# New order tables for layers 1 to 3, without filler products on TensorE

## The chip, the cores and the metric

One Trainium2 chip (trn2), all 8 cores. Each core works on its own part and none waits for another. The time is the device time of the slowest core, in microseconds; a median of several runs is quoted.

## The reference

32 graphs with 512 nodes and 256 features go through four residual layers, each on `h = relu(layernorm(x))`:

```python
x = x + gcn(h, adj)     # layer 0: normalised adjacency, linear, batch norm over all graphs, relu
x = x + mha(h, adj)     # layer 1: 8 heads of 32, softmax over the neighbours, output projection
x = x + gin(h, adj)     # layer 2: sum over neighbours, linear to 1024, rmsnorm, silu, linear to 256
x = x + gat(h, adj)     # layer 3: 4 heads of 64, scores e_i + e_j, leaky relu, masked softmax
```

Layer 0's batch norm needs sums over all graphs; the other layers treat each graph by itself.

## The kernel before

Every core computes layer 0 for all 32 graphs (the first pass, up to about 350 us of the span), so that it has the batch norm's sums without talking to other cores. Then it does layers 1 to 3 for its own four graphs, g = 0 to 3 (the second pass, from about 365 us). The change touches the second pass alone.

The second pass is written as steps. A step is a small function of g that waits on semaphores, issues a few instructions of one engine and signals. The dictionary `ORDER` (lines 57 to 157) lists for each engine, and for the SyncE queue that issues the DMAs, the order in which the steps are issued. `second_pass` (L454) goes through the list and calls each step; what stands behind a step on an engine waits for it, though its own inputs may be there. Steps of different graphs and layers are woven into each other: while layer 1 of graph g runs, layer 2 of g-1 and layer 3 of g-2 fill in. The names:

- `p.x1`, `p.rstd`, `p.norm`: layer 1's input (batch norm applied, three VectorE passes over 128x1024 from L1217, then statistics) and its normalisation; `p.flip`, `p.flipc`, `p.flipl`: turning it and splitting it in high and low parts; `p.q0` to `p.v1` (L1502): the projections, each as three products; `p.sort...` on SyncE: moving q and k by heads.
- `a.nat0` to `a.nat7` (L1668, four products each) and `a.max` (L1289, two reductions each): the scores' row maxima. `a.shift`, `a.shiftc`, `a.putshift` (L1681, L903, L611) turn them and put them beside q.
- `a.scores` (L1693), `a.exp` (L871), `a.mask` on GpSimd (L758) and `a.vmask` on VectorE (L1278), `a.values` (L1707), `a.headc`, `a.div`, `a.wo`: layer 1's eight heads, in pairs. The mask needs `a.edges0` and `a.edges1` (L1242), made from adjacency halves that `a.load0` and `a.load1` (L558) bring.
- `b.load`, `b.edges` (L1336), `b.eye` (L1345), `b.agg` (L1737), `b.hid` (L1502), `b.sumsq`, `b.sum`, `b.scale`, `b.tanh`, `b.silu`, `b.out2` (L1781): layer 2. `b.prepare` (L1203 and on) sets up weights once, in g=0.
- `b.flip3`, `b.e` (L1812), `b.vt`, `b.v30`, `b.v31` (L1802), `h.spread`, `h.prob` (L1448), `h.values` (L1848), `h.head`, `h.store`: layer 3.
- `w.first:n` and `w.last:n` (`keep_warm`, L1854 to 1861): n filler products of 128x512 whose result nobody reads. `w.first` writes to `bank[2]`, which is not in use until layer 3 of g=0; `w.last` to a half of `pair[1]` once layer 1 of g=3 is done with it. There are 210 and 128 of them, in 40 and 20 places of TensorE's order.

```python
for _ in range(n):
    nc.tensor.matmul(into, sel3[:, 0, :], sel3[:, :, :].rearrange("p h n -> p (h n)"), start=True, stop=True)
```

Of the kernel before, what the change touches and what calls it, by code (L numbers as in the profile page):

```python
# [69 lines left out]
a.scores31:1 a.values10:1 b.hid7:0 a.scores41:1 w.first:1 a.scores50:1 a.values11:1 w.first:5 b.sum:0 a.scores60:1  # L70
a.scores51:1 a.values20:1 w.first:1 a.values21:1 w.first:4 a.scores70:1 a.scores61:1 b.spread:0 p.flip:2 a.scores71:1
w.first:5 a.values30:1 a.values31:1 p.q0:2 p.q1:2 p.k0:2 p.k1:2 p.v0:2 p.v1:2 w.first:5 a.nat0:2 b.out20:0 a.nat1:2
b.out21:0 a.nat2:2 b.out22:0 a.nat3:2 b.out23:0 a.nat4:2 a.wo0:1 a.wo1:1 w.first:4 a.nat5:2 b.flip30:0 b.flip31:0
a.nat6:2 b.e:0 a.nat7:2 b.agg0:1 a.shift:2 b.agg1:1 b.vt:0 a.scores01:2 a.scores00:2 b.v30:0 b.hid0:1 a.scores10:2
b.hid1:1 b.hid2:1 a.scores11:2 b.v31:0 a.values00:2 a.scores20:2 h.spread0:0 a.values01:2 a.scores30:2 a.scores21:2
h.values00:0 a.scores31:2 a.scores40:2 h.values01:0 b.hid3:1 h.spread1:0 a.values10:2 a.values11:2 a.scores50:2
a.scores41:2 b.hid4:1 b.hid5:1 a.scores51:2 h.values10:0 a.scores60:2 h.values11:0 a.values20:2 b.hid6:1 h.spread2:0
a.scores70:2 b.hid7:1 a.values21:2 a.scores61:2 p.flip:3 b.sum:1 a.scores71:2 h.values20:0 b.spread:1 h.values21:0
p.q0:3 p.k0:3 a.values30:2 h.spread3:0 p.q1:3 p.k1:3 a.values31:2 h.values30:0 p.v0:3 p.v1:3 h.values31:0 a.nat0:3
b.out20:1 a.nat1:3 b.out21:1 a.nat2:3 b.out22:1 a.nat3:3 b.out23:1 a.wo0:2 a.nat4:3 a.wo1:2 a.nat5:3 b.flip30:1  # L80
b.flip31:1 b.e:1 a.nat6:3 b.agg0:2 b.vt:1 a.nat7:3 b.agg1:2 a.shift:3 b.v30:1 b.hid1:2 a.scores00:3 a.scores01:3
b.v31:1 a.scores10:3 b.hid0:2 h.spread0:1 b.hid3:2 a.scores20:3 b.hid2:2 a.scores11:3 h.values00:1 a.values00:3
b.hid4:2 b.hid5:2 a.scores30:3 a.scores21:3 a.values01:3 a.scores40:3 b.hid6:2 h.values01:1 a.scores31:3 a.values10:3
h.spread1:1 a.values11:3 a.scores41:3 a.scores50:3 b.hid7:2 h.values10:1 h.values11:1 b.sum:2 a.scores51:3 h.spread2:1
a.values20:3 a.scores60:3 a.scores61:3 b.spread:2 a.scores70:3 a.values21:3 h.values20:1 h.values21:1 a.scores71:3
a.values30:3 h.spread3:1 a.values31:3 w.last:3 h.values30:1 h.values31:1 b.out20:2 b.out21:2 b.out22:2 b.out23:2
w.last:4 a.wo1:3 a.wo0:3 w.last:9 b.flip30:2 w.last:3 b.flip31:2 w.last:3 b.e:2 b.agg0:3 b.vt:2 b.agg1:3 b.v30:2
b.hid0:3 b.v31:2 b.hid1:3 h.spread0:2 b.hid2:3 b.hid3:3 w.last:1 h.values00:2 h.values01:2 b.hid5:3 h.spread1:2
b.hid4:3 b.hid7:3 b.hid6:3 h.values10:2 h.values11:2 w.last:3 b.sum:3 h.spread2:2 w.last:4 b.spread:3 w.last:3
# [12 lines left out]
a.vmask5:1 a.div0:1 b.scale0:0 a.vmask6:1 a.vmask7:1 p.flipl:2 b.scale1:0 b.silu0:0 b.silu1:0 b.scale2:0 p.qlow:2
b.scale3:0 b.silu2:0 p.klow:2 b.silu3:0 a.max00:2 a.max01:2 a.div1:1 a.max11:2 a.max10:2 a.max20:2 b.x30:0 a.max21:2
a.max30:2 a.max31:2 b.x31:0 b.stats3:0 a.max41:2 a.max40:2 a.xmid0:1 a.xmid1:1 a.max50:2 a.max51:2 b.stats:1 a.max60:2
a.max61:2 a.max70:2 a.max71:2 a.edges0:2 b.factors:0 b.vcol:0 b.aggl0:1 b.aggl1:1 b.low:0 a.edges1:2 b.v3c0:0
a.vmask0:2 p.x1:3 b.v3c1:0 a.vmask1:2 h.prob0:0 h.head0:0 a.vmask2:2 a.vmask3:2 h.prob1:0 h.head1:0 a.div0:2
a.vmask4:2 a.vmask5:2 h.prob2:0 a.vmask6:2 b.ms:1 p.flipl:3 a.vmask7:2 b.scale0:1 b.scale1:1 b.scale2:1 b.scale3:1
h.head2:0 b.silu0:1 b.silu1:1 h.prob3:0 p.qlow:3 b.silu2:1 b.edges:1 b.silu3:1 p.klow:3 a.max00:3 a.max01:3 h.head3:0
a.max11:3 a.max10:3 a.div1:2 a.max20:3 b.x30:1 a.max21:3 a.edges0:3 a.max30:3 a.max31:3 b.x31:1 b.stats3:1 a.max41:3
a.max40:3 a.max50:3 a.xmid1:2 a.xmid0:2 b.stats:2 b.eye:2 a.max51:3 b.factors:1 a.max60:3 a.max61:3 a.max70:3  # L110
a.max71:3 b.vcol:1 b.aggl0:2 b.aggl1:2 b.v3c0:1 b.v3c1:1 b.low:1 h.prob0:1 a.edges1:3 a.vmask0:3 a.vmask1:3 a.vmask2:3
h.head0:1 a.vmask3:3 h.prob1:1 a.div0:3 h.head1:1 b.ms:2 a.vmask4:3 h.prob2:1 a.vmask5:3 b.scale0:2 b.scale1:2
b.scale2:2 b.silu0:2 b.scale3:2 a.vmask6:3 h.head2:1 a.vmask7:3 h.prob3:1 b.silu1:2 b.silu2:2 b.silu3:2 h.head3:1
b.edges:2 b.x30:2 a.div1:3 b.x31:2 b.stats3:2 b.eye:3 a.xmid1:3 a.xmid0:3 b.stats:3 b.factors:2 b.low:2 b.vcol:2
b.aggl0:3 b.aggl1:3 b.v3c0:2 b.v3c1:2 h.prob0:2 h.head0:2 h.prob1:2 h.head1:2 b.ms:3 h.prob2:2 b.scale0:3 b.scale1:3
# [1794 lines left out]
```

## Time and profile before

| | us |
|---|---|
| median of 3 runs | 928.64 (925.93 to 941.9) |
| the profiled execution | 925.23 |
| its span, slowest core (core 5) | 923.4 |
| spans of the 8 cores | 918.6 to 923.4 |
| mean granted TensorE clock, per core | 0.963 to 0.967 |
| busy: TensorE / VectorE / ScalarE / GpSimd | 828.3 / 641.4 / 469.2 / 379.1 |

PE is TensorE's products, PEld its weight loads, DVE VectorE, ACT ScalarE, POOL GpSimd, SPq SyncE's DMA issues. Times in rows are us from the start of the span. A clock of 1.00 is 2.4 GHz and 0.50 is 1.2 GHz. Products overlap in the pipeline, so the length of a group is from its first start to its last end. L and a number is a line of the kernel.

### The profile page before, as it was taken

To read this page: it belongs to the slowest core of one execution; us is meant where nothing else is said; L and a number is where in the kernel's file an instruction comes from. 1 tells how busy PE (TensorE), PEld (TensorE's weight loads), DVE (VectorE), ACT (ScalarE), POOL (GpSimd) and SP (SyncE) were. 2 spreads that over 40 slices of the span, in tenths; PEclk is the share of its full clock that TensorE was granted. 3 is DMA by queue.
4 is the path that set the end of the run, shared out by engine and by line. 5 is a ranking of instruction groups with operands and counts; after the bars stand their busy time and mean duration, and the time that the engine had idled before them with its cause. 6 is when DMAs were issued, how large, how long until landed. Compare 5 with 4: busy or idle time off the path is not lost.

```text
span 923.4 us, 13769 instructions; the slowest of 8 cores (918.6 to 923.4 us)
## 1 busy us (share of the span) xinstructions
PE 828.3 (90%) x4923; PEld 674.1 (73%) x4923; DVE 641.4 (69%) x1275; ACT 469.2 (51%) x842; POOL 379.1 (41%) x438
## 2 busy tenths in 40 slices
...
GB/s 222 160 160 248 245 204 139 181 185 160 176 190 160 206 46 1 57 171 1 1 113 94 47 1 15 144 70 1 1 58 193 2 1 1 68 1 1 23 0 23
DMA packets 55427, 87.08 MB, mean 94 GB/s; under 512 B 4896, under 2 KB 26272, under 8 KB 55360
## 3 DMA queue, kind: packets, MB, share of 16 engines
...
q8 instruction: 39, 0.64, 0.3%
...
## 4 chain that ended last, share of the span: by engine, by line
PE 64%; DVE 18%; issue 5%; POOL 4%; ACT 4%; DMA 3%; SPq 2%; DVEq 0%; POOLq 0%; ACTq 0%
PE pair L1527 17%; PE obank L1538 5%; PE bank L1781 5%; PE bank L1848 5%; PE obank L1707 4%; PE pair L1502 4%; PE bank L1502 3%; PE bank L1861 3%; DVE minus_max L1289 3%; PE bank L1538 2%; PE bank L1512 2%; PE bank L1737 2%; DVE pT L1278 2%; PE pair L1693 2%; PE bank L1567 2%
## 5 line engine op out<-in xcount | busy, mean ns | idle before, releaser
L758 POOL TENSOR_TENSOR pT<-pT,node_edge 128x1024 f32<-128x1024 f32 x32 | 75.3, 2359 | 137.3 <-ACT pT L871 137.1
L1527 PE MATMUL pair<-wqkv_s,q_parts 128*128 128x258 f32 x768 | 99.4, 290 | 2.2 <-DVE wqkv_s L1073 2.2
L1527 PEld LDWEIGHTS pair<-wqkv_s,q_parts 128*128 128x128 f32 x768 | 96.5, 195 | 2.3 <-issue 2.3
L1527 PE MATMUL pair<-w_room,k_parts 128*128 128x258 f32 x768 | 96.8, 285 | 0.0
L840 ACT ACTIVATE y_s<-pair,diag 128x257 f32<-128x257 f32 x128 | 56.8, 467 | 77.8 <-PE pair L1527 77.2
L871 ACT ACTIVATE pT<-pair 128x1024 f32<-128x1024 f32 x64 | 64.2, 1025 | 62.4 <-PE pair L1693 43.2
L1527 PEld LDWEIGHTS pair<-w_room,k_parts 128*128 128x128 f32 x768 | 93.9, 190 | 0.0
L1289 DVE TENSOR_REDUCE minus_max<-pair 128x2 f32<-128x1024 f32 x64 | 75.5, 1217 | 19.1 <-PE pair L1668 19.0
L1707 PE MATMUL obank<-pT,v 128*64 128x512 f32 x256 | 64.8, 633 | 21.1 <-DVE pT L1278 16.7
L1538 PE MATMUL obank<-y_s 128*128 128x258 f32 x256 | 78.9, 390 | 0.0
L663 POOL TENSOR_TENSOR diag<-diag,minus_half 128x8 f32<-128x8 f32 x32 | 60.3, 1885 | 37.1 <-DVE diag L1058 31.0
L1278 DVE TENSOR_TENSOR pT<-pT,node_edge 128x1024 f32<-128x1024 f32 x32 | 50.2, 1580 | 32.2 <-ACT pT L871 32.1
L808 ACT ACTIVATE b_at<-hid,diag 128x256 f32<-128x256 f32 x128 | 66.2, 590 | 7.9 <-POOL diag L717 7.9
L1861 PE MATMUL bank<-sel 128*128 128x512 f32 x210 | 60.6, 423 | 0.0
L1781 PE MATMUL bank<-w_s,hid 128*128 128x256 f32 x256 | 57.9, 383 | 0.0
L1707 PEld LDWEIGHTS obank<-pT,v 128*64 128x64 f32 x256 | 16.6, 141 | 54.2 <-issue 24.6
L1848 PEld LDWEIGHTS bank<-v,p3T 128*128 128x128 f32 x448 | 52.3, 192 | 4.7 <-DVE p3T L1448 3.1
L675 POOL TENSOR_TENSOR d_ve<-d_mv,minus_one 128x4 f32<-128x4 f32 x4 | 1.7, 428 | 129.1 <-DVE d_mv L1028 129.1
L1036 DVE BATCH_NORM_STATS2 diag<-hid 128x6 f32<-128x256 f32 x128 | 44.8, 413 | 13.5 <-DMA hid<-in_x 13.5
L1538 PEld LDWEIGHTS bank<-y_s 128*128 128x128 f32 x256 | 48.5, 190 | 7.1
L1781 PEld LDWEIGHTS bank<-w_s,hid 128*128 128x128 f32 x256 | 47.8, 190 | 8.1 <-issue 1.7
L1848 PE MATMUL bank<-v,p3T 128*128 128x65 f32 x448 | 52.7, 274 | 0.6 <-DVE p3T L1448 0.6
...
## 6 DMA issues: line engine op xcount, KB each, us to landing
...
```

The costliest lines, as they stand in the source:

```text
L758: nc.gpsimd.tensor_tensor(half, half, node_edge[:, 0:2, :], ALU.mult).then_inc(a_masked[0].sem, 1)
L808: i = nc.scalar.activation(c_hs[:, t, :], c_x[g % ABUF][:, t, :], ACT.Relu, bias=c_shift[:, g % 2, t:t + 1], scale=c_scale[:, g % 2, t:t + 1])
L871: nc.scalar.activation(dst, pair[p][:, :, :], func, **more).then_inc(a_copied[p].sem, 1)
L1278: nc.vector.tensor_tensor(half, half, node_edge[:, 2:4, :], ALU.mult).then_inc(a_masked[1].sem, 1)
L1289: nc.vector.tensor_reduce(minus_max[:, t * H1 + 2 * two_heads:t * H1 + 2 * two_heads + 2], pair[p][:, :, :], AX.X, ALU.max, negate=True).t ...
L1502: i = nc.tensor.matmul(dst, a(x, k), b(y, k), start=k == 0 and n == 0, stop=k == K - 1 and n == len(PRODUCTS) - 1)
L1527: i = nc.tensor.matmul(agg_sum[t], c_parts[g % 2][:, a, k, t * P:(t + 1) * P], c_hs_parts[g % 2][:, b, k, :], start=k == 0 and n == 0, sto ...
L1538: i = nc.tensor.matmul(gram[k], y[:, k * P:(k + 1) * P], y[:, k * P:YC], start=g == 0 and t == 0, stop=g == G - 1 and t == T - 1)
L1707: last = nc.tensor.matmul(obank[2 * DH1 * i:2 * DH1 * (i + 1), :], two_heads[:, DH1 * i:DH1 * (i + 2)], pT[:, i, k, :], start=k == 0, stop ...
L1781: i = nc.tensor.matmul(dst[:, (t % 2) * D:(t % 2 + 1) * D], hid[:, k, t * P:(t + 1) * P], w2_s[:, k, :], start=k == 0, stop=k == KH - 1)
L1848: i = nc.tensor.matmul(dst[:, t * w:(t + 1) * w], probs[:, k, t * P:(t + 1) * P], v3[:, k * H3 + h, :], start=k == 0, stop=k == T - 1)
L1861: nc.tensor.matmul(into, sel3[:, 0, :], sel3[:, :, :].rearrange("p h n -> p (h n)"), start=True, stop=True)
```

## The change

All five order tables are replaced, and the tensor table has no `w.first` and no `w.last` left. The steps are the same ones, each once per graph; their contents are the same but for two waits. Parts of the tables, before and after:

```diff
     "tensor": """
-p.flip:0 w.first:7 p.q0:0 p.q1:0 p.k0:0 p.k1:0 p.v0:0 p.v1:0 w.first:5 a.nat0:0 w.first:8 a.nat1:0 w.first:10 a.nat2:0
-w.first:8 a.nat3:0 w.first:8 a.nat4:0 w.first:10 a.nat5:0 w.first:8 a.nat6:0 w.first:8 a.nat7:0 w.first:8 a.shift:0
...
+ p.flip:0 p.q0:0 p.q1:0 p.k0:0 p.k1:0 p.v0:0 p.v1:0 a.nat0:0 a.nat1:0
+ a.nat2:0 a.nat3:0 a.nat4:0 a.nat5:0 a.nat6:0 a.nat7:0
...
-p.q1:1 p.k0:1 p.k1:1 p.v0:1 p.v1:1 a.wo0:0 a.nat0:1 a.wo1:0 w.first:2 a.nat1:1 w.first:15 a.nat2:1 w.first:8 a.nat3:1
-b.agg0:0 a.nat4:1 b.agg1:0 w.first:2 a.nat5:1 w.first:8 a.nat6:1 b.hid0:0 w.first:2 a.nat7:1 b.hid1:0 w.first:3
...
+p.k1:1 a.wo0:0 a.wo1:0 p.v0:1 p.v1:1 a.nat0:1 a.nat1:1 a.nat2:1 b.agg0:0 a.nat3:1
+b.agg1:0 a.nat4:1 a.nat5:1 b.hid0:0 b.hid1:0 a.nat6:1 b.hid2:0 b.hid3:0 a.nat7:1 b.hid5:0
...
-b.out21:3 w.last:26 b.flip30:3 w.last:2 b.flip31:3 w.last:3 b.e:3 w.last:15 b.vt:3 w.last:2 b.v30:3 h.spread1:3
-w.last:3 b.v31:3 w.last:4 h.spread0:3 w.last:11 h.values00:3 h.values01:3 h.values10:3 h.spread2:3 h.values11:3
...
+b.out23:3 b.out21:3 b.flip30:3 b.flip31:3 b.e:3 b.vt:3 b.v30:3 b.v31:3
+ h.spread0:3 h.spread1:3 h.values00:3 h.values01:3 h.values10:3 h.spread2:3 h.values11:3
...
     "vector": """
...
-p.x1:0 a.edges0:0 p.flipl:0 p.qlow:0 a.edges1:0 p.klow:0 a.max00:0 a.max01:0 a.max11:0 a.max10:0 a.max20:0 a.max21:0
+p.x1:0 p.flipl:0 a.edges0:0 p.qlow:0 p.klow:0 a.max00:0 a.max01:0 a.max10:0 a.max11:0 a.max20:0 a.max21:0 a.max30:0
+a.max31:0 a.max41:0 a.max40:0 a.edges1:0 a.max50:0 a.max51:0 a.max61:0 a.max60:0 a.max70:0 a.max71:0 p.x1:1 a.vmask0:0
...
-a.edges0:1 a.max30:1 a.max31:1 a.max41:1 b.aggl0:0 a.edges1:1 a.max40:1 a.max50:1 a.max51:1 b.aggl1:0 a.max60:1
-a.max61:1 a.max70:1 a.max71:1 a.vmask0:1 a.vmask1:1 b.edges:0 p.x1:2 a.vmask2:1 b.eye:1 a.vmask3:1 b.ms:0 a.vmask4:1
...
+a.max20:1 a.edges1:1 a.max31:1 b.aggl0:0 a.max30:1 a.max40:1 a.max41:1 b.aggl1:0 a.max50:1 a.max51:1 b.edges:0
+a.max61:1 a.max60:1 a.max71:1 a.max70:1 p.x1:2 a.vmask0:1 a.vmask1:1 a.vmask2:1 a.vmask3:1 a.vmask4:1 a.vmask5:1
+b.ms:0 a.div0:1 b.scale0:0 b.scale1:0 b.scale2:0 p.flipl:2 a.vmask6:1 a.vmask7:1 b.silu0:0 b.silu1:0 b.scale3:0
...
+a.max21:2 a.max20:2 b.eye:1 b.x31:0 b.stats3:0 a.xmid0:1 a.max31:2 a.xmid1:1 a.max30:2 b.stats:1 a.max40:2 a.max41:2
...
     "sync": """
...
-p.sortkh:1 p.sortkl:1 p.sortqh:1 p.sortql:1 a.load:2 a.load1:1 a.putshift:1 b.load:1 p.sortkh:2 p.sortkl:2 a.load0:2
...
+p.sortkh:1 p.sortkl:1 p.sortqh:1 a.load1:1 p.sortql:1 a.load0:2 a.load:2 b.load:1 a.putshift:1 a.load1:2 p.sortkh:2
...
@@ a_wo(q), TensorE @@
-                    if q == 0:
-                        pe.wait_ge(*a_divided.upto(g, K))
+                    pe.wait_ge(*a_divided.upto(g, K))
@@ b_hid(t), TensorE @@
-                    if t == 0:
+                    if t < 2:
                         for j in range(K):
```

In places the new table issues `b.hid1` ahead of `b.hid0`. In the second pass of g=1 `a.edges0:1` stands ahead of `p.flipl:1`, before the maxima. `b.prepare:0` keeps its place behind `a.vmask3:0`.

## Rows read from the trace of the kernel before

**Rows 1.** Windows by stage of the slowest core (length, busy per engine, clock, DMA).

```profile
470.00:567.00 97.00, 78.30 (x343) 49.05 (x342) 64.97 (x68) 41.35 (x60) 42.68 (x26) 0.89 0.24 60
567.00:786.00 219.00, 205.71 (x1070) 145.52 (x1069) 166.19 (x271) 112.57 (x165) 75.99 (x56) 0.97 0.21 51
...
843.00:861.00 18.00, 17.45 (x113) 14.55 (x113) 16.82 (x35) 5.24 (x8) 1.89 (x2) 1.00 0.00 1
```

**Rows 2.** Instructions of the fillers' line: count, min/median/max ns, first and last start, form.

```profile
L1861 PE MATMUL bank<-sel x210: 387/393/795, 377.4 to 598.5; 128*128 128x512 f32 x105
L1861 PE MATMUL pair<-sel x128: 387/393/791, 782.6 to 910.7; 128*128 128x512 f32 x128
```

**Rows 3.** Windows of 1 us on TensorE: length, busy, granted clock, DMA share, GB/s.

```profile
353.00:354.00 1.00, 0.43 (x4) 1.00 0.00 0
...
357.00:358.00 1.00, 0.00 (x0) 0.50 0.00 0
...
376.00:377.00 1.00, 1.00 (x6) 0.50 0.00 0
...
381.00:382.00 1.00, 1.00 (x6) 1.00 0.07 16
```

**Rows 4.** Timeline, max stage of g=0: start, length, engine, operands, idle before and releaser.

```profile
396.36 0.51 PE L1668 MATMUL pair<-high_parts 32*128 32x512 f32 x4
...
396.79 2.09 PE L1861 MATMUL bank<-sel 128*128 128x512 f32 x8
396.89 2.36 DVE L1289 TENSOR_REDUCE minus_max<-pair 128x2 f32<-128x1024 f32 x2 [0.64 <-PE pair L1668]
```

**Rows 5.** Timeline: b.e and b.v3 at a clock of 0.5.

```profile
713.54 3.75 PE L1812 MATMUL bank<-p3T,att_w 128*128 128x512 f32 x4 [0.78 <-ACT p3T L935]
...
619.15 3.54 PE L1802 MATMUL bank<-w_s,p3T 128*128 128x256 f32 x8
```

**Rows 6.** Timeline, tail of g=3.

```profile
883.08 0.66 PE L1492 MATMUL bank<-ident,p3T 128*128 128x128 f32 x4 [1.65 <-ACT p3T L788]
...
885.86 1.96 PE L1812 MATMUL bank<-p3T,att_w 128*128 128x512 f32 x4
...
892.67 1.99 PE L1802 MATMUL bank<-w_s,p3T 128*128 128x256 f32 x8
...
901.61 3.79 PE L1848 MATMUL bank<-v,p3T 128*128 128x65 f32 x32 [0.28 <-DVE p3T L1448]
```

**Rows 7.** Timeline, head stage of g=1: VectorE's edges and b.eye, the values behind them.

```profile
521.00 2.30 DVE L1336 TENSOR_SCALAR edge<-b_at 128x2048 uint8<-128x2048 f32 x1
...
535.25 6.87 DVE L1345 SCALAR_TENSOR_TENSOR w_s<-ident,eps_s,b_at 128x128 f32<-128x128 f32 x4
...
543.31 3.68 PE L1707 MATMUL obank<-pT,v 128*64 128x512 f32 x8 [7.95 <-DVE pT L1278]
```

**Rows 8.** Waits of TensorE, 470 to 570 us (total, times, longest); timeline of the same stage.

```profile
PE obank L1707 <- DVE pT L1278: 9.2, 2, 7.9
...
PE obank L1707 <- POOL pT L758: 1.8, 1, 1.8
...
516.47 4.60 DVE L1278 TENSOR_TENSOR pT<-pT,node_edge 128x1024 f32<-128x1024 f32 x2 [8.52 <-ACT pT L871]
...
521.13 1.94 PE L1707 MATMUL obank<-pT,v 128*64 128x512 f32 x8 [1.27 <-DVE pT L1278]
```

**Rows 9.** Timeline, max stage of g=1: the adjacency DMA, who waits, the step at half clock.

```profile
477.91 5.95 SPq L592 DMA_DIRECT2D q_parts<-high_parts  x8
...
487.53 0.43 SPq L558 DMA_DIRECT2D a_at<-in_adjT  x1
...
495.35 0.69 DVE L1242 TENSOR_SCALAR node_edge<-a_at 128x1024 bf16<-128x1024 f32 x1 [4.52 <-DMA a_at<-in_adjT]
...
497.28 0.80 PE L1668 MATMUL pair<-high_parts 32*128 32x512 f32 x4 [4.20 <-issue]
498.11 2.36 DVE L1289 TENSOR_REDUCE minus_max<-pair 128x2 f32<-128x1024 f32 x2 [0.93 <-PE pair L1668]
```

More of the change, by code:

```diff
@@ L70 @@
[L70 to L89, printed above, removed]
@@ new lines @@
+a.shift:1 a.scores00:1 a.scores01:1 a.scores10:1 b.hid4:0 a.scores20:1 a.scores11:1 a.values00:1
+a.scores21:1 a.values01:1 a.scores30:1 b.hid6:0 b.hid7:0 a.scores31:1 a.scores40:1 a.values10:1 a.values11:1
+a.scores50:1 a.scores41:1 a.scores60:1 a.scores51:1 a.values20:1 b.sum:0 a.scores61:1 a.scores70:1
+a.values21:1 b.spread:0 a.scores71:1 p.flip:2 a.values30:1 p.q0:2 p.q1:2 a.values31:1 p.k0:2 p.k1:2 p.v0:2
+p.v1:2 b.out20:0 a.nat0:2 b.out21:0 a.nat1:2 b.out22:0 a.nat2:2 b.out23:0 a.wo0:1 a.nat3:2 a.wo1:1 b.flip30:0 a.nat4:2
@@ new lines @@
+b.flip31:0 b.e:0 a.nat5:2 b.agg0:1 a.nat6:2 b.agg1:1 b.vt:0 a.nat7:2 b.v30:0 a.shift:2 b.hid0:1 a.scores00:2
+a.scores01:2 b.hid1:1 b.v31:0 a.scores10:2 b.hid3:1 h.spread0:0 a.scores20:2 a.scores11:2 b.hid2:1 a.values00:2
+a.values01:2 h.values00:0 a.scores30:2 a.scores21:2 h.values01:0 a.scores40:2 a.scores31:2 b.hid5:1 a.values10:2
+b.hid4:1 h.spread1:0 a.scores41:2 a.values11:2 a.scores50:2 b.hid7:1 h.values10:0 a.scores60:2 h.values11:0
+a.scores51:2 b.hid6:1 h.spread2:0 a.scores61:2 a.values20:2 a.values21:2 a.scores70:2 b.sum:1 h.values20:0
@@ new lines @@
+h.values21:0 b.spread:1 p.flip:3 a.scores71:2 h.spread3:0 a.values30:2 p.q0:3 a.values31:2 p.q1:3 p.k0:3 p.k1:3 p.v0:3
+p.v1:3 h.values30:0 h.values31:0 a.nat0:3 b.out20:1 a.nat1:3 b.out21:1 a.nat2:3 b.out22:1 b.out23:1 a.wo0:2 a.nat3:3
+a.wo1:2 a.nat4:3 b.flip30:1 b.flip31:1 b.e:1 a.nat5:3 b.agg0:2 a.nat6:3 b.agg1:2 b.vt:1 a.nat7:3 b.v30:1 b.hid0:2
+b.hid1:2 a.shift:3 b.v31:1 a.scores00:3 b.hid2:2 h.spread0:1 a.scores01:3 a.scores10:3 b.hid3:2 a.scores20:3 b.hid4:2
+a.scores11:3 b.hid5:2 a.values00:3 a.scores21:3 a.values01:3 a.scores30:3 h.values00:1 h.values01:1 b.hid6:2
@@ new lines @@
+a.scores31:3 h.spread1:1 b.hid7:2 a.scores40:3 a.scores41:3 a.values10:3 a.values11:3 a.scores50:3 h.values10:1
+h.values11:1 b.sum:2 a.scores51:3 h.spread2:1 a.scores60:3 b.spread:2 a.values20:3 a.values21:3 a.scores70:3
+a.scores61:3 h.values20:1 h.values21:1 h.spread3:1 a.scores71:3 a.values30:3 h.values30:1 h.values31:1 b.out22:2
+a.values31:3 b.out20:2 b.out23:2 b.out21:2 a.wo0:3 a.wo1:3 b.flip30:2 b.flip31:2
+b.e:2 b.agg0:3 b.vt:2 b.agg1:3 b.v30:2 b.hid1:3 b.v31:2 b.hid0:3 h.spread0:2 b.hid3:3 b.hid2:3 b.hid5:3 h.values00:2
@@ L102 @@
[L102 to L115, printed above, removed]
+p.x1:0 p.flipl:0 a.edges0:0 p.qlow:0 p.klow:0 a.max00:0 a.max01:0 a.max10:0 a.max11:0 a.max20:0 a.max21:0 a.max30:0
@@ new lines @@
+a.max31:0 a.max41:0 a.max40:0 a.edges1:0 a.max50:0 a.max51:0 a.max61:0 a.max60:0 a.max70:0 a.max71:0 p.x1:1 a.vmask0:0
+a.vmask1:0 a.vmask2:0 a.vmask3:0 b.prepare:0 a.vmask4:0 a.vmask5:0 a.div0:0 a.vmask6:0 a.vmask7:0 a.edges0:1 p.flipl:1
+b.eye:0 a.div1:0 p.qlow:1 p.klow:1 a.xmid1:0 a.xmid0:0 b.stats:0 a.max01:1 a.max00:1 a.max10:1 a.max11:1 a.max21:1
+a.max20:1 a.edges1:1 a.max31:1 b.aggl0:0 a.max30:1 a.max40:1 a.max41:1 b.aggl1:0 a.max50:1 a.max51:1 b.edges:0
+a.max61:1 a.max60:1 a.max71:1 a.max70:1 p.x1:2 a.vmask0:1 a.vmask1:1 a.vmask2:1 a.vmask3:1 a.vmask4:1 a.vmask5:1
@@ new lines @@
+b.ms:0 a.div0:1 b.scale0:0 b.scale1:0 b.scale2:0 p.flipl:2 a.vmask6:1 a.vmask7:1 b.silu0:0 b.silu1:0 b.scale3:0
+p.qlow:2 b.silu2:0 b.silu3:0 a.div1:1 p.klow:2 a.edges0:2 a.max00:2 a.max01:2 a.max11:2 a.max10:2 b.x30:0 a.edges1:2
+a.max21:2 a.max20:2 b.eye:1 b.x31:0 b.stats3:0 a.xmid0:1 a.max31:2 a.xmid1:1 a.max30:2 b.stats:1 a.max40:2 a.max41:2
+a.max50:2 a.max51:2 b.factors:0 a.max60:2 a.max61:2 b.aggl0:1 b.vcol:0 a.max71:2 a.max70:2 b.aggl1:1 b.low:0 b.v3c0:0
+a.vmask0:2 b.v3c1:0 h.prob0:0 a.vmask1:2 p.x1:3 a.vmask2:2 h.head0:0 a.vmask3:2 h.prob1:0 a.vmask4:2 h.head1:0
@@ new lines @@
+a.vmask5:2 h.prob2:0 a.div0:2 b.ms:1 a.vmask6:2 h.head2:0 b.scale0:1 b.scale1:1 p.flipl:3 a.vmask7:2 b.scale2:1
+b.silu0:1 b.scale3:1 b.silu1:1 p.qlow:3 h.prob3:0 p.klow:3 b.silu2:1 b.silu3:1 a.max01:3 a.max00:3 h.head3:0 a.max11:3
+a.max10:3 a.div1:2 b.x30:1 a.max21:3 a.edges0:3 a.max20:3 b.edges:1 b.x31:1 b.stats3:1 a.max30:3 a.xmid1:2 a.xmid0:2
+a.max31:3 b.stats:2 a.max41:3 a.max40:3 b.eye:2 a.max50:3 a.max51:3 b.factors:1 a.max61:3 a.max60:3 b.vcol:1 b.aggl0:2
+b.aggl1:2 a.max70:3 a.max71:3 a.edges1:3 b.v3c0:1 b.v3c1:1 b.low:1 h.prob0:1 a.vmask0:3 a.vmask1:3 h.head0:1
@@ L116 @@
+a.vmask2:3 a.vmask3:3 h.prob1:1 a.vmask4:3 h.head1:1 b.ms:2 a.div0:3 a.vmask5:3 h.prob2:1 b.scale0:2 b.scale1:2
+b.scale2:2 b.silu0:2 h.head2:1 b.scale3:2 h.prob3:1 b.silu1:2 b.silu2:2 b.silu3:2 a.vmask6:3 a.vmask7:3 h.head3:1
+b.edges:2 b.eye:3 b.x31:2 a.div1:3 b.x30:2 b.stats3:2 a.xmid0:3 a.xmid1:3 b.stats:3 b.factors:2 b.vcol:2 b.aggl0:3
+b.aggl1:3 b.v3c0:2 b.low:2 b.v3c1:2 h.prob0:2 h.head0:2 h.prob1:2 h.head1:2 b.ms:3 h.prob2:2 b.scale0:3 b.scale1:3
 b.scale2:3 b.scale3:3 h.head2:2 b.silu0:3 h.prob3:2 b.silu1:3 b.silu2:3 b.silu3:3 h.head3:2 b.x31:3 b.x30:3 b.stats3:3
-b.edges:3 b.factors:3 b.vcol:3 b.low:3 b.v3c0:3 b.v3c1:3 h.prob0:3 h.prob1:3 h.head0:3 h.prob2:3 h.head1:3 h.prob3:3
+b.factors:3 b.vcol:3 b.v3c0:3 b.low:3 b.edges:3 b.v3c1:3 h.prob0:3 h.prob1:3 h.head0:3 h.prob2:3 h.head1:3 h.prob3:3
```

68 lines of the change are left out of this document (32 added, 36 removed).

## The prediction

> **What bounds the kernel now.** Four views, in this order. The windows by stage [rows 1]: from 567 us on TensorE is busy 205.7 of 219 us, so there its own work is the bound; in 470 to 567 us it is busy only 78.3 of 97 us, at a mean clock of 0.89, and other engines set the pace; at 843 to 861 us VectorE is nearly as busy as TensorE. The clock is 0.97 and 1.00 there. The view of the fillers' line [rows 2]: 210 and then 128 filler products, the first from 377.4 us, the last at 910.7 us. They lie in g=0, g=1 and the tail of g=3; from 598.5 to 782.6 us there are none. So the change has two parts of opposite sign: the clock loses its cover in the first 100 us of the second pass and in the last 80, and the order tables move what the engines wait for. The waits of 470 to 570 us and the timeline there say what the tables can win; one-microsecond windows and stretches at 1.2 GHz price the clock.
>
> **What the fillers do.** In windows of 1 us [rows 3] the clock still reads 1.00 (2.4 GHz) at 353 us, as TensorE falls idle, 0.50 (1.2 GHz) at 357, and is 1.00 again at 381, within 5 us of when continuous work began at 376. In the max stage of g=0 (a.nat and a.max) [rows 4] one step is four products, eight to ten fillers, two reductions; VectorE waits 0.64 us per step for the products and reduces for 2.36 us, and the fillers lie beside the reductions. They hold the clock and delay nothing here: the eight from 396.79 us end at 398.88, the reductions at 399.25. I give 1 us in all of g=0 for fillers that run over elsewhere.
>
> **Prices at 1.2 GHz** [rows 5]: four products of b.e take 3.75 us against 1.96 in the tail [rows 6], eight of b.v3 3.54 against 1.99, half of a.values 3.68 [rows 7] against 1.94 [rows 8].
>
> **Without fillers, g=0.** (1) The first products start at about 380 us as now, but the clock was raised by seven fillers ahead of them; now it rises up to 5 us into them, 3.5 taken. They run back to back, so half of that is lost: +1.8 us. (2) The max stage then has 0.5 us of products in 3 us. I take the clock to fall in it. The price stands in g=1, where the same step ran at 1.2 GHz [rows 9]: products 0.80 us instead of 0.51, VectorE's wait 0.93 instead of 0.64. Seven steps by 0.29 are +2.0 us. (3) a.edges1:0 moves from under the projections into this stage, where VectorE is the bound: 0.69 us a piece [rows 9], +0.7. (4) The turn of the shifts and the first two scores at half clock: +0.8, an estimate from the ratio above. (5) In the head stage each pair of heads has 3.9 us of values products in a chain of about 8 us (values, exp, two masks on GpSimd, values). Without fillers TensorE is busy about two thirds of the time. The row of g=1 with 78.3 of 97 us busy holds 0.89 with long gaps in it, so I expect the clock up for most and two of the eight values groups at half: 2 x 1.74 = +3.5. Bounds: 0, and all eight, +14. (6) Run-over fillers gone: -1. Sum for g=0: **+7.8 us**. The stall by b.prepare in that stage stays, since its place is the same.
>
> **New tables, g=1.** What goes: (a) VectorE waits 4.52 us for a.edges0/1's adjacency DMA, issued at 487.53 us, behind the sorts and a.load:2; TensorE is idle as long and goes on at 1.2 GHz [rows 9]. Now a.load1:1 stands ahead of p.sortql:1 and a.load:2. TensorE's idle time there, about 4.2 us, and some 1.8 us of half-clock work go: -6. (b) In the head stage b.edges:0, p.x1:2 and b.eye:1 hold VectorE from 521.00 us, b.eye alone 6.87 us [rows 7], and the masks behind them keep TensorE waiting 9.2 us in two waits, 7.9 the longer [rows 8]; the values after it ran at half clock, +1.7, and a further 1.8 us was a wait for GpSimd's masks. In the new table b.edges:0 and p.x1:2 stand ahead of a.vmask0:1, where VectorE now waits 8.52 us for the first exponentials [rows 8], and b.eye:1 goes behind the maxima of g=2. -12.7. What comes: a.edges1:1 now stands after six maxima, and its DMA can be issued only behind p.sortqh:1, whose eight issues end at about 484 us [rows 9]; six us to land make 490, and VectorE reaches it at about 485; half of that is under b.agg: +2.5. b.edges:0 among the maxima: 2.3 us with contention, +1.5. Three max steps before b.agg0 let the clock fall into it: +2. One more dip: +1. b.scale0 to 2 ahead of p.flipl:2: +1.5. Sum for g=1: -18.7 + 8.5 = **-10.2 us**, between -18.7 (nothing comes) and 0 (the stall only moves).
>
> **Middle, 567 to 843 us.** TensorE is the bound and its products are the same; new order within it: **-1 us**, between -4 and +4, since all idle time on TensorE there is 13.3 us in 219 and a new stall would be seen at once.
>
> **843 to 876 us.** VectorE and the gate chain set the pace; 31 fillers go. The clock may fall and the 64 products of b.out2:3, back to back, then begin at half: **+1.5 us** (0 to +3).
>
> **Tail, from 876 us** [rows 6]. TensorE is idle from the end of b.out2 to 883.08 us but for fillers, so it starts at 1.2 GHz: the two turns +0.6, b.e +1.8, b.vt +0.3, b.v30 +1.6, part of b.v31 +0.7; from this 1.6 us go, by which fillers now hold b.v31 back (it starts at once instead). First probabilities: +3.4. Then TensorE is idle under the first of them and values of head 0 (3.79 us now) run partly at half: +1.9. **+5.3 us** (bounds +1 and +14, the latter with every product there at half). The two added waits (a_wo, b_hid) come behind waits that already hold their predecessors; both are over by then: 0. SyncE: a.putshift:1 now stands behind b.load:1, which waits for b.edges:0; that is done before the last maxima, so 0, up to +3 if its 1 MB is in the way.
>
> **Sum:** 7.8 - 10.2 - 1 + 1.5 + 5.3 = +3.4 us. The profiled execution took 925.2 us (span 923.4): 928.6. The median of the runs is 928.6, 3.4 above it; on that basis **932 us**. A measurement of this kernel tells about 2% (18.6 us) from no change.
>
> **Rivals.** *A, slower: the clock stays down in the head stages.* In g=0 every values group stays at 1.2 GHz: +14 instead of +3.5; g=1, where hidden products fill in, +4 more, the tail +4. Sum 3.4 + 10.5 + 4 + 4 = +22, **950 us**. For it: nothing else holds the clock in g=0, and it fell soon after 353 us. Against: at half clock the same products take twice the time, so TensorE is nearly always busy, and busy stretches have always raised it. It decides once more than six of the eight groups run at half. The same skill page, section HAM oscillation, says that a kernel pays the transition at every gap and not once; that is this case in its words. *B, faster: the tables win more.* g=1 gives its whole -18.7, the middle -4, g=0 costs only 4, the tail 3: -14.2 with the 1.5 of b.out2, **914 us**. For it: the waits there are long and named; against: each moved piece needs its time somewhere. *C: the stalls only move.* p.x1 or the edges wait for their DMAs in the new place, g=1 gives nothing: 3.4 + 10.2 = +13.6, **942 us**. For it: the table of before has such unseen waits, the new one may.
>
> **How the numbers follow.** Forecast 0.50 (own range 924 to 940), C 0.18, A 0.18, B 0.14. The low end takes in most of B, the high end A's middle: 914 to 950. Slower by over 2% (947.2) is A's upper two thirds and C's edge: 0.16. Faster by over 2% (910) is B's tail: 0.06. Same: 0.78.
>
> **What would show it.** Right: clock 0.5 in the max stage of g=0 with steps of 3.3 us instead of 3.04; head stage of g=0 3 to 4 us longer; TensorE's wait for pT <- DVE in g=1 under 4 us; b.e in the tail 3.7 us. Wrong: head stage of g=0 at 0.5 throughout (A), a wait for a DMA at a.edges1:1 over 6 us (C), the clock at 1.0 in the max stage (B).

## The result and the profile after

The changed kernel takes 943.87 us (median of 4 runs, 940.63 to 947.26). On the same chip the kernel before took 925.93 to 928.64 us. The ratio is 1.0176, with a 95% interval of 1.0126 to 1.0225: 1.8% slower, and the interval reaches over the 2% that the prediction names as the border. The forecast was 932 us, its own range 924 to 940, and most likely no change that can be told. In several of the runs below the cores of one die ran at a lower clock throughout; those times are left out, and where the profiled run was one of them, a core of the other die is read.

The profiled execution took 943.24 us. From the page of its profile, the line of the span and, in 40 slices, the busy share of TensorE and VectorE and the granted clock:

```profile
span 941.5 us, 13080 instructions; the slowest of 8 cores (932.1 to 941.5 us)
...
PE   0999999999999992538877899899989988998577
...
DVE  3677788887887735476567478776876595354243
...
PEclk9999999999999995756888879899989999886765
```

The clock is low in two places: where the second pass starts (slices 16 to 19), and in the last six slices, from about 800 us. The windows by stage (length, busy per engine with its count, clock, DMA), after and then before:

```profile
377.00:470.00 93.00, 57.93 (x206) 28.75 (x207) 55.32 (x72) 33.15 (x43) 20.68 (x12) 0.69 0.28 68
470.00:567.00 97.00, 79.27 (x335) 49.58 (x334) 63.12 (x79) 50.55 (x73) 37.99 (x26) 0.84 0.25 66
567.00:776.00 209.00, 194.43 (x1010) 136.69 (x1009) 159.97 (x262) 103.67 (x152) 79.10 (x56) 0.95 0.22 51
776.00:861.00 85.00, 75.20 (x363) 61.38 (x363) 43.19 (x97) 26.79 (x44) 15.45 (x17) 0.82 0.06 19
877.00:941.00 64.00, 42.09 (x166) 35.57 (x164) 23.92 (x57) 6.16 (x10) 1.56 (x4) 0.60 0.03 9
```

```profile
776.00:861.00 85.00, 82.86 (x456) 65.90 (x456) 52.40 (x116) 31.86 (x52) 15.53 (x17) 1.00 0.07 19
877.00:923.00 46.00, 39.11 (x232) 31.83 (x230) 22.39 (x55) 6.15 (x10) 2.45 (x4) 1.00 0.04 12
```

The mean clock of a stage does not tell its loss, though. I read that from milestones, the end of the same group of products in both traces, in us from the start of the span (core 5 before, core 7 after):

| end of | before | after | shift |
|---|---|---|---|
| maxima of g=0 | 414.4 | 417.0 | +2.5 |
| a.values of g=0 | 463.0 | 466.0 | +3.0 |
| a.scores of g=1 | 562.6 | 552.6 | -10.0 |
| b.out2 of g=2 | 801.0 | 792.7 | -8.3 |
| h.values of g=2 | 861.5 | 861.4 | -0.1 |
| b.out2 of g=3 | 875.5 | 877.3 | +1.8 |
| start of g=3's probabilities | 898.8 | 904.3 | +5.4 |
| the span | 923.4 | 941.5 | +18.1 |

So the tables win 10 us, and 8 of them still stand at 800 us. Then 10 are lost by 877, and 16 more by the end. The table compares one core with one core, and the cores of one kernel differ by up to 9 us (932.1 to 941.5). Counted from each core's first product of the second pass, the medians of the eight cores shift by +2.1 at the end of g=0's values, -9.6 at the end of g=1's scores and +15.1 at the end of the last products. What a stage takes is alike on all cores: from the end of b.out2 of g=2 to that of g=3 74.5 us before and 84 to 85 after, from g=3's first values product to its last 17.3 before and 29.9 after. The timeline of TensorE shows how. Columns: start, length, instruction and operands, count, in brackets the idle time before and who ended it.

```profile
842.25 7.09 PE L1846 MATMUL bank<-v,p3T 128*128 128x65 f32 x32
...
854.35 7.09 PE L1846 MATMUL bank<-v,p3T 128*128 128x65 f32 x32 [2.98 <-DVE p3T L1447]
861.23 16.08 PE L1779 MATMUL bank<-w_s,hid 128*128 128x256 f32 x64
884.01 1.11 PE L1491 MATMUL bank<-ident,p3T 128*128 128x128 f32 x4 [6.70 <-ACT p3T L787]
...
887.71 3.75 PE L1810 MATMUL bank<-p3T,att_w 128*128 128x512 f32 x4 [0.78 <-ACT p3T L934]
...
896.77 3.33 PE L1800 MATMUL bank<-w_s,p3T 128*128 128x256 f32 x8 [0.44 <-DVE v L1415]
900.89 1.99 PE L1800 MATMUL bank<-w_s,p3T 128*128 128x256 f32 x8 [0.78 <-DVE v L1433]
...
907.04 7.09 PE L1846 MATMUL bank<-v,p3T 128*128 128x65 f32 x32 [2.58 <-DVE p3T L1447]
...
923.21 6.92 PE L1846 MATMUL bank<-v,p3T 128*128 128x65 f32 x32
929.93 7.03 PE L1846 MATMUL pair<-v,pT 128*128 128x65 f32 x32
```

A group of 32 values products of layer 3 (records of the trace, which has each of the program's 64 values products per graph twice) takes 7.0 us; in the tail of before it takes 3.79 [rows 6]. The last four groups run from 907 to 937 us with one gap, of 1.26 us ahead of 922.64 us, and all of them at 1.2 GHz. The clock was up before them and fell while TensorE waited 2.58 us for the first probabilities, as the windows of 1 us show. Other work brings the clock back: b.v3 does (3.33 us, then 1.99), and b.out2 does too. Windows on TensorE alone, ahead of h.values of g=3 (1 us), in them and in b.out2 of g=3 (2 us):

```profile
905.00:906.00 1.00, 0.00 (x0) 1.00 0.00 0
...
907.00:908.00 1.00, 0.96 (x5) 0.50 0.00 0
...
916.00:918.00 2.00, 2.00 (x11) 0.50 0.00 0
```

```profile
862.00:864.00 2.00, 2.00 (x6) 0.50 0.25 86
866.00:868.00 2.00, 2.00 (x11) 1.00 0.00 0
```

TensorE is busy 2.00 of 2.00 us in all three of the longer ones. What the other engines made it wait for in 470 to 570 us (total, times, longest), where before had 9.2 us for VectorE's masks [rows 8], and VectorE at the adjacency DMA, where it had waited 4.52 us [rows 9]:

```profile
PE pair L1667 <- DVE minus_max L1288: 7.6, 3, 2.5
...
PE obank L1706 <- DVE pT L1277: 0.4, 1, 0.4
```

```profile
492.23 0.69 DVE L1241 TENSOR_SCALAR node_edge<-a_at 128x1024 bf16<-128x1024 f32 x1 [3.62 <-DMA a_at<-in_adjT]
```

### The profile page after: what moved, and what is told of

The parts are those of the page before. It is cut to its first block, busy times and chain, and to the rows that moved or that the text cites. A ratio compares the mean times of both kernels' runs of the same rounds, so it can differ in the third digit from the quotient of the medians.

```text
span 941.5 us, 13080 instructions; the slowest of 8 cores (932.1 to 941.5 us)
## 1 busy us (share of the span) xinstructions
PE 798.3 (85%) x4585; PEld 646.4 (69%) x4585; DVE 624.1 (66%) x1275; ACT 469.5 (50%) x842; POOL 377.3 (40%) x438
## 4 chain that ended last, share of the span: by engine, by line
PE 71%; DVE 9%; ACT 6%; issue 5%; POOL 3%; DMA 3%; SPq 2%; DVEq 0%; POOLq 0%; ACTq 0%
PE pair L1526 19%; PE obank L1706 6%; PE obank L1537 6%; PE bank L1846 5%; PE bank L1779 5%; PE pair L1501 4%; PE bank L1501 4%; PE bank L1735 3%; DVE minus_max L1288 3%; PE bank L1537 3%; PE bank L1511 3%; PE pair L1692 2%; ACT pT L870 2%; PE pair L1667 2%; PE bank L1810 2%
## 5 line engine op out<-in xcount | busy, mean ns | idle before, releaser
L757 POOL TENSOR_TENSOR pT<-pT,node_edge 128x1024 f32<-128x1024 f32 x32 | 71.9, 2252 | 123.8 <-ACT pT L870 123.8
L1706 PE MATMUL obank<-pT,v 128*64 128x512 f32 x256 | 72.2, 698 | 6.1 <-ACT rden L926 4.9
L1846 PEld LDWEIGHTS bank<-v,p3T 128*128 128x128 f32 x448 | 65.1, 232 | 10.4 <-DVE p3T L1447 7.3
L1846 PE MATMUL bank<-v,p3T 128*128 128x65 f32 x448 | 65.8, 316 | 5.6 <-DVE p3T L1447 5.6
L1692 PE MATMUL pair<-q_parts,k_parts 97*128 97x512 f32 x128 | 47.0, 474 | 17.0 <-issue 8.7
L1779 PE MATMUL bank<-w_s,hid 128*128 128x256 f32 x256 | 59.8, 392 | 0.0
L1501 PE MATMUL bank<-hT,w_room 128*128 128x512 f32 x192 | 53.0, 419 | 1.0 <-ACT hsq L945 0.9
```

The costliest lines, as they stand in the source:

```text
L757: nc.gpsimd.tensor_tensor(half, half, node_edge[:, 0:2, :], ALU.mult).then_inc(a_masked[0].sem, 1)
L1501: i = nc.tensor.matmul(dst, a(x, k), b(y, k), start=k == 0 and n == 0, stop=k == K - 1 and n == len(PRODUCTS) - 1)
L1692: i = nc.tensor.matmul(dst[:, b, :], k_parts[0:ROW_SHIFT + 1, h, k * P:(k + 1) * P], q_parts[0:ROW_SHIFT + 1, h, :], start=True, stop=True)
L1706: last = nc.tensor.matmul(obank[2 * DH1 * i:2 * DH1 * (i + 1), :], two_heads[:, DH1 * i:DH1 * (i + 2)], pT[:, i, k, :], start=k == 0, stop ...
L1779: i = nc.tensor.matmul(dst[:, (t % 2) * D:(t % 2 + 1) * D], hid[:, k, t * P:(t + 1) * P], w2_s[:, k, :], start=k == 0, stop=k == KH - 1)
L1846: i = nc.tensor.matmul(dst[:, t * w:(t + 1) * w], probs[:, k, t * P:(t + 1) * P], v3[:, k * H3 + h, :], start=k == 0, stop=k == T - 1)
```

## The experiments

The theory after the result: the tables give what was forecast; the fillers' removal costs about 28 us, nearly all behind 776 us, because layer 3's values products don't bring the clock back once it has fallen. The rival: the new order of the last 160 us is worse by itself, whatever the clock.

**The two halves apart.** First the old tables with all `w.` steps deleted:

```diff
-p.flip:0 w.first:7 p.q0:0 p.q1:0 ...
+p.flip:0 p.q0:0 p.q1:0 ...
```

> The old order tables with all 338 fillers taken out, nothing else. Theory CLOCK (the loss is the missing fillers, above all in the heads of layer 3 after 840 us, where 65-column products at 1.2 GHz do not bring the clock back; the new tables win 8 to 12 us in g=1): 952 to 957 us, the last head stage of g=3 from first probabilities to the end about 33 us long instead of 20, and the 9 us of waits for pT by VectorE in g=1 still there. Theory TABLE (the new tables' order in the tail costs the time, the fillers little): 928 to 934 us.

958.13 and 963.49 us, somewhat more than the 952 to 957 expected; TensorE's wait for VectorE's masks in g=1 is there again, 9.8 us in all (core 0). Against before, g=1's scores end at +0.4 us, b.out2 of g=2 at +1.9, h.values of g=2 at +10.1 and the span at +28.6 (952.0, core 0). With the old tables too, what the fillers up to 800 us are worth is about 2 us on this core (4 by the medians of the eight cores, at b.out2 of g=2), and the loss has the same place as in the changed kernel. Its tail (core 0) shows the same lengths:

```profile
918.30 6.37 PE L1848 MATMUL bank<-v,p3T 128*128 128x65 f32 x32 [2.82 <-DVE p3T L1448]
...
940.47 7.03 PE L1848 MATMUL pair<-v,pT 128*128 128x65 f32 x32
```

Then the new tables with the old fillers back, each ahead of the step that it stood ahead of: all of them, the 128 `w.last` alone, the 210 `w.first` alone, and all but four.

```diff
- h.spread0:3 h.spread1:3 h.values00:3 ...
+ w.last:4 h.spread0:3 h.spread1:3 w.last:11 h.values00:3 ...
```

> The new tables with the old fillers put back, each ahead of the step it stood ahead of. Theory CLOCK: the tail from the end of b.out2:3 to the end is 48 us again instead of 64 and 776 to 861 us loses some 8 to 10 us, while the 8 to 12 us won in g=1 stay: 914 to 920 us, faster than both kernels. Theory TABLE: 936 to 942 us.

933.58 and 937.60 us; on die 0 the spans are 908.8 to 912.6 us. In the new order the four `w.first` ahead of `a.nat5:2` write to the bank that `b.flip3` and `b.e` of g=0 then use; in this kernel and in the one with the 210 `w.first` alone layer 3 of g=0 is computed from other values.

> The new tables with only the 128 w.last fillers (after layer 1 of g=3). CLOCK: nearly all of the loss comes back, 918 to 922 us; the head stage of g=0 still at 1.2 GHz in part and 2 to 4 us longer. TABLE: 940 us or more.

916.23, 916.58 and 918.70 us: below both kernels (before took 925.93 and 928.64 us beside the changed kernel, 933.14 and 943.64 us beside this one, for which no interval is given). The span ends at 914.4 us, 9.0 before that of before: the 10 us of the tables, nearly all kept to the end. Its last groups (core 1):

```profile
889.85 2.68 PE L1859 MATMUL pair<-sel 128*128 128x512 f32 x11
892.60 3.79 PE L1846 MATMUL bank<-v,p3T 128*128 128x65 f32 x32
...
902.67 3.68 PE L1846 MATMUL bank<-v,p3T 128*128 128x65 f32 x32
906.18 3.74 PE L1846 MATMUL pair<-v,pT 128*128 128x65 f32 x32
```

> The new tables with only the 210 w.first fillers (g=0 and g=1). CLOCK: 3 to 5 us come back in g=0 and g=1, none in the tail: 938 to 941 us, the tail still 64 us long. My recorded forecast had priced g=0 at 7.8 us: then 936. TABLE: as the changed kernel, 943 us.

941.47, 944.50 and 948.36 us, as the changed kernel without any filler (940.63 to 947.26). By the medians of the eight cores, from the start of the second pass, g=0's values end 4.5 us earlier than in the changed kernel, g=1's scores 1.0 us earlier, and the start of b.out2 of g=2 shows no gain (397.9 against 397.0). So what these 210 fillers win in g=0 is gone by g=2.

> The new tables with both kinds of fillers, 206 w.first and 128 w.last (the four w.first ahead of a.nat5:2 are left out, since b.flip30:0 has by then taken their PSUM bank in the new order). CLOCK: 914 to 918 us, 8 to 12 below the kernel before. If w.first is worth nothing on the new tables: as e3_after_last, 917 to 919.

916.54 and 918.24 us, no less than with `w.last` alone: `w.first` wins nothing here that the time shows. The rival that the new order of the tail is worse falls: with the clock held it is 9 us ahead all the way.

**Which of the `w.last`.** Of the 128, only the 54 in the two head stages (31 with g=2's heads, 23 with g=3's):

```diff
-h.values20:2 h.values21:2 h.spread3:2 h.values30:2 ...
+w.last:3 h.values20:2 h.values21:2 w.last:8 h.spread3:2 w.last:13 h.values30:2 ...
```

> The new tables with only 54 w.last fillers, those that stand in the head stages of layer 3 for g=2 and g=3 (from b.sum:3 on to h.values30:2, and from h.spread0:3 on). CLOCK: these are where the loss lies: of the 28 us between the changed kernel and e3_after_last some 20 come back, 922 to 926 us; b.e:3 stays at 1.2 GHz (3.75 us). Rival BEGINNING (what matters is that the clock is up as b.out2 and b.e begin): 938 or more.

924.60 us at the lowest; spans on die 0 915.0 to 921.1 us, against 932.1 to 941.5 in the changed kernel. So 54 fillers bring back about 20 of the 28 us, with b.e of g=3 still at 3.75 us. Each stage by itself:

> The changed kernel with 23 w.last fillers, only in g=3's head stage at the very end: 4 ahead of h.spread0:3, 11 ahead of h.values00:3, 8 ahead of h.spread3:3. All steps run. Theory (TensorE's clock falls under the probabilities of the last graph and the 128x65 values products don't raise it again, and what this costs is simply their half speed, one stage at a time): the four groups of 32 values products take 3.8 us each instead of 7.0, the end comes 12 to 14 us earlier than in the changed kernel, 929 to 932. In the run with the 11 alone two of the four were at full speed. Rival (the fillers are needed in both head stages, since what is won at the very end depends on how the stage before went): less than 8 us won.

931.13 and 931.15 us, 12 below the changed kernel, as the theory has it. All four groups of g=3 are back to full speed (core 7, span 929.4 us):

```profile
904.78 2.66 PE L1859 MATMUL pair<-sel 128*128 128x512 f32 x11
907.53 3.79 PE L1846 MATMUL bank<-v,p3T 128*128 128x65 f32 x32
...
914.93 2.09 PE L1859 MATMUL pair<-sel 128*128 128x512 f32 x8
...
917.59 3.68 PE L1846 MATMUL bank<-v,p3T 128*128 128x65 f32 x32
921.11 3.74 PE L1846 MATMUL pair<-v,pT 128*128 128x65 f32 x32
```

> The changed kernel with 31 w.last fillers, only in the stage where g=2's heads and g=3's layer 2 run (776 to 861 us): 3 ahead of b.sum:3, 4 of b.spread:3, 3 of h.values20:2, 8 of h.spread3:2, 13 of h.values30:2. All steps run. Theory (the same clock loss, 8 to 12 us of it, sits in this stage): h.values of g=2 end 8 to 12 us before the changed kernel's 861.4 us, the tail after that is as in the changed kernel, with the values groups at 7 us, and the time is 932 to 936. With the run that fills g=3's stage alone the two savings add up to the one of the run with both sets (20 to 24 us in spans). Rival (layer 3 of g=3 at the end absorbs the gain or starts at a lower clock): under 5 us won.

932.88 us at the lowest, median 937.02 (up to 941.70), ratio to before 1.0102 (1.0054 to 1.0150). The stage from 776 us is at a clock of 0.96, both later values groups of g=2 take 3.79 us, and the tail has its 7 us groups as before (core 3):

```profile
776.00:861.00 85.00, 79.89 (x420) 64.56 (x417) 41.04 (x95) 26.86 (x44) 15.42 (x17) 0.96 0.08 25
```

```profile
846.83 3.79 PE L1846 MATMUL bank<-v,p3T 128*128 128x65 f32 x32 [0.31 <-DVE p3T L1447]
...
917.60 7.03 PE L1846 MATMUL pair<-v,pT 128*128 128x65 f32 x32
```

h.values of g=2 end at 850.6 us here and at 861.4 in the changed kernel, but 4.6 of these 10.8 us stand between the two cores already at the start of b.out2 of g=2 (772.0 and 776.6), ahead of the first filler. The lengths tell what the fillers bring. From the end of b.out2 of g=2 to that of g=3 it is 76.4 us with the 31 fillers and 84.6 without: 8.1 us, 6.2 of them from the second values group to the fourth and 2.0 in b.out2, which takes 14.07 us instead of 16.08. The values of g=3 take 17.3 us with the 23 fillers and 29.9 without: 12.6 us. Their sum, 20.7, stands beside the kernel with both sets, where the two lengths are 76.6 and 17.3 us (core 3), 20.6 us less than in the changed kernel. Each stage pays its own loss.

**How the clock falls and what brings it back.** Only the eleven fillers ahead of `h.values00:3`:

> The new tables with one group of 11 fillers, under the first probabilities of g=3. If values products back to back hold the clock at 2.4 GHz once it is up: both halves of head 0 in 3.7 us, the tail 8 to 12 us shorter, 932 to 936 us. If they let it fall: head 0 starts fast, the later heads run at 1.2 GHz (7 us each), the tail 2 to 4 us shorter, 940 us.

936.86, 938.25 and 941.51 us; ratio to before 1.0047 (0.9888 to 1.0206), which alone says nothing. The trace does (core 3); g=3's values take 24.1 us in it, 5.9 less than in the changed kernel, between the two outcomes that I had named:

```profile
903.75 2.66 PE L1859 MATMUL pair<-sel 128*128 128x512 f32 x11
906.50 3.79 PE L1846 MATMUL bank<-v,p3T 128*128 128x65 f32 x32
...
912.20 1.89 PE L1846 MATMUL pair<-v,pT 128*128 128x65 f32 x16
916.25 0.76 PE L1835 MATMUL pair<-u_parts,sel 128*128 128x512 f32 x1 [2.16 <-DVE x L1463]
916.81 6.92 PE L1846 MATMUL bank<-v,p3T 128*128 128x65 f32 x32
923.53 7.03 PE L1846 MATMUL pair<-v,pT 128*128 128x65 f32 x32
```

The fillers carry 2.4 GHz over the wait for the first probabilities. Two groups of values products then run at 2.4 GHz. One pause of 2.16 us, for the normalisation of head 0 on VectorE, follows, and the next two groups run at 1.2 GHz to the end. The same products kept the clock for 7.5 us and then didn't regain it.

They do not always keep it. In the changed kernel it falls in g=2's heads at 838 us: TensorE had run the second values group from 833.38 to 837.17 us, sat idle for 0.29 us and gone on with eight products of one column. Windows of 1 us (core 7):

```profile
837.00:838.00 1.00, 0.71 (x7) 1.00 0.00 0
838.00:839.00 1.00, 1.00 (x6) 0.54 0.00 0
```

So a pause is not needed for the loss. With three fillers ahead of these eight products and four behind, as in the run with 31, it did not fall.

Is more activity between them enough? One filler after every fourth values product of g=3, all inside the groups:

```diff
                                                  v3[:, k * H3 + h, :], start=k == 0, stop=k == T - 1)
+                        if g == OWN - 1:
+                            nc.tensor.matmul(pair[1][:, 1, :], sel3[:, 0, :], ...)
```

> The new tables without w.first and w.last, but one 512-column filler after each four values products of g=3, 16 in all (0.22 us each at 2.4 GHz, 0.43 at 1.2). CLOCK in the form that the kind of product decides and not only busy time: with the fillers among them the clock rises within head 0 and stays, the last head stage 6 to 10 us shorter than the changed kernel's 33. If busy time alone decides, it stays at 1.2 GHz as it did in 13 us of unbroken values products, and the fillers cost 16 x 0.43 = 7 us more.

949.49 and 951.64 us, ratio 1.0226 (1.0128 to 1.0324), and g=3's heads take 35.9 us (902.1 to 938.0, core 0) where the changed kernel has 29.9. The clock reads 0.50 throughout the heads, so the fillers among the products do not raise it, against what I had expected (core 7):

```profile
908.00:940.00 32.00, 31.27 (x131) 29.35 (x131) 10.45 (x26) 0.00 (x0) 0.00 (x0) 0.50 0.00 1
```

Busy time alone doesn't decide it either, since b.out2 raises the clock at the same 2.00 of 2.00 us. Is it the width of the values products?

```diff
-i = nc.tensor.matmul(dst[:, t * w:(t + 1) * w], probs[...], v3[:, k * H3 + h, :], ...)
+i = nc.tensor.matmul(dst[:, :4 * w], probs[...], v3[:, k * H3:k * H3 + 4, :] (as 260 columns), ...)
```

> The changed kernel with the 128 values products of g=3's heads (128x65 each) widened to 128x260: they take the same weights and four blocks of the features in place of one, so that g=3's heads are not what the reference computes; nothing else is changed and there are no fillers. Theory (what keeps the clock at 1.2 GHz there is that the products are narrow beside their weight loads; wide ones, as those of b.out2, bring it back): the clock goes from 0.50 to 1.00 within some 5 us of the first group, groups 2 and 3 of the 32 products take about 7.5 us, and the end is within 4 us of the changed kernel though four times the columns run. Rival (it isn't the width; a filler after each fourth product left the clock at 0.50 too, so these heads hold it down in another way): the clock stays 0.50, each group takes some 15 us, and the end is 25 to 35 us later.

944.64 us, and 942.8 us of span on core 0 of the profiled execution, 1.3 more than the changed kernel's slowest core, with four times the columns in g=3's heads. The timeline and windows of 2 us on TensorE:

```profile
904.91 10.21 PE L1847 MATMUL bank<-v,p3T 128*128 128x260 f32 x32 [2.59 <-DVE p3T L1447]
...
923.94 7.18 PE L1847 MATMUL bank<-v,p3T 128*128 128x260 f32 x32
930.95 7.18 PE L1847 MATMUL pair<-v,pT 128*128 128x260 f32 x32
```

```profile
905.00:907.00 2.00, 2.00 (x5) 0.50 0.00 0
...
909.00:911.00 2.00, 2.00 (x6) 0.53 0.00 0
911.00:913.00 2.00, 2.00 (x11) 1.00 0.00 0
```

The clock is up 6 us after the first of them, and stays up over a pause of 1.26 us ahead of 923.63 us. Position, weights, waits and number of products are those of the changed kernel; the width differs, and with it the columns of PSUM that they write. So what leaves the clock down here is that these products are 65 columns wide. No run has a width between 65 and 260, and none tells the width by itself from the width beside the weight load that goes with each product.

**What the tables win.** The changed kernel with five steps back in their old places:

```diff
-p.x1:2 a.vmask0:1 a.vmask1:1 a.vmask2:1 a.vmask3:1 ... a.max20:2 b.eye:1
+a.vmask0:1 a.vmask1:1 b.edges:0 p.x1:2 a.vmask2:1 b.eye:1 a.vmask3:1 ...
```

> The changed kernel with five steps of g=1's head stage back where the kernel before had them: VectorE's b.edges:0 and p.x1:2 behind a.vmask1:1, b.eye:1 behind a.vmask2:1, GpSimd's p.rstd:2 behind b.rrms:0, SyncE's b.load:1 behind a.putshift:1. All steps run, no fillers. Theory (the ten microseconds that the new tables win by 700 us come from VectorE's long steps no longer standing between two masks of g=1's head stage): g=1's scores end 8 to 10 us later than in the changed kernel (552.6 us there), TensorE's waits for the masked probabilities rise from 0.4 us to about 9 in that stage, most of the shift lasts to 700 us, and the time is 6 to 10 us over the changed kernel, about 950 to 954. Rival (the win is the order of the other engines in that stage, and these five places are not needed for it): the scores end within 3 us of the changed kernel and the time is within 3 us.

952.67 us in the middle (951.16 to 953.01), 8.8 over the changed kernel; ratio to before 1.0265 (1.0243 to 1.0287). The scores of g=1 end at 562.2 us instead of 552.6, and one wait of 8.9 us is back:

```profile
PE obank L1706 <- DVE pT L1277: 8.9, 1, 8.9
```

The theory holds and its rival falls: 9 of the 10 us are these five steps, VectorE's long ones no longer standing between two masks and what goes with them. Which of the five carries how much was not tried.

## Why the prediction was wrong

**Right: what the tables win.** Forecast -10.2 us for g=1. Measured are -13.0 from g=0's values (+3.0) to g=1's scores (-10.0), of which b.out2 of g=2 still has most at 800 us (-8.3). The parts: up to the end of the maxima a sum of 0 was forecast (-6, and +6 of what comes), and -0.6 measured; VectorE still waits 3.62 us for the adjacency DMA, which lands at 492.2 us where I had 490. The head stage was to give 12.7 less 2.5 and gave 12.4; the run with five steps put back ends g=1's scores 9.6 us later.

**Right with a too large sum: g=0.** Forecast +7.8, measured +3.0 at the end of its values (+2.1 by the medians of the eight cores). Here the mechanism held and the size did not. The max stage does what the row of g=1 said: steps of 3.33 us instead of 3.04, +2.5 by its end. The head stage adds 0.5 us where 3.5 stood. The clock fell there more than forecast: the window 425 to 466 us has 0.75. But before had a 4.54 us wait for VectorE in it and a group at half speed behind that wait; half-speed products now fill this time. The run with `w.first` alone puts what the fillers carry in g=0 at 4.5 us.

**Right: the start of the tail; the middle as far as 786 us.** The middle was to give 1 us, and from b.out2 of g=0 to the start of b.out2 of g=2 (786.95 before, 776.65 after) the shift stays at -10.3. But the forecast's middle goes on to 843 us, and there, at the end of g=2's second values group (843.3 and 837.2), the shift is -6.2: +4 us instead of -1. The reasoning on this stretch names no fillers to lose, though 23 of the 128 stand in it, from 782.6 us [rows 2]. Some 2 of the 4 us are b.e of g=2 at 1.2 GHz (3.75 us instead of 1.95) and what stands around it, and 2 come from a group of layer 1's values products that the new order puts inside b.out2 of g=2; the kernels with fillers have it there too. From b.out2 of g=3 to the first probabilities +3.4 us were forecast and 5.4 - 1.8 = +3.6 measured; b.e takes 3.75 us as forecast.

**Wrong: the values products of layer 3.** Two terms fail, in the same way. "Values of head 0 run partly at half: +1.9" measured 29.9 - 17.3 = +12.6: not part of one group but all four run at half, 4 x 3.2 = 12.8 us. The tail as a whole cost 16.2 us, more even than its upper bound of +14 "with every product there at half"; that bound was added up wrong, for 3.4 and 12.8 make 16.2. And "843 to 876 us: +1.5" measured +8.0 (from -6.2 to +1.8): 6 in g=2's third and fourth values groups, for which no term stood, and 2 in b.out2 of g=3, which began at half as forecast. The premise behind both is the sentence against rival A, that busy stretches have always raised the clock. I had seen it for projections, b.out2 and fillers, and had no row of values products back to back at 1.2 GHz. For 30 us they stay at 1.2 GHz; 128x260 ones in their place don't. The Trainium skill ("TensorE: Matmul & The Clock Gate", section "What's actually happening") brings the clock to full speed after a short busy stretch; b.out2's rows agree, up within some 4 us from 862, and those of h.values, 907 to 937 us, don't, so the measurement decides.

**Rival A** had the mechanism, the clock down in the head stages, and the wrong stages and prices: it put 10.5 of its 18.5 us in g=0 and 4 in the tail. g=0 gave none of them, the tail and g=2's heads nearly all. The time, 943.87 us, lies above the forecast's own range (924 to 940). Rival C (942 us) comes nearest in time, but its mechanism is refuted: TensorE's wait for masked probabilities in g=1 fell from 9.2 to 0.4 us, though VectorE's for the adjacency DMA went only from 4.52 to 3.62.
